# Moving a router's LayerNorm into the attention ahead of it, and its normalising to another engine

## The chip, the core and the metric

One Trainium2 chip; the program runs on one of its NeuronCores. The metric is the device time in microseconds (us) of one execution. All times below are in us unless marked ns. Engines: TensorE (PE, its weight load PEld), VectorE (DVE), ScalarE (ACT), GpSimd (POOL), and SyncE (SP), which here only starts transfers.

## The reference

Four layers on x of 4 x 512 x 256 float32, each an attention and a mixture of experts, both on LayerNorm(x) and both added to x:

```
x = x + L0_xcond(_layernorm(x), ctx, ...)      # 16 heads, 64 context keys per batch
x = x + L0_ffn(_layernorm(x), gate_w, w1, w2)  # top 2 of 8 experts, gelu
x = x + L1_xcond(...);  x = x + L1_ffn(...)    # router with bias; 8 routed and 2 shared, all dense
x = x + L2_xcond(...);  x = x + L2_ffn(...)    # attention local in 64 keys; router with bias, relu, capacity
x = x + L3_xcond(...);  x = x + L3_ffn(...)    # as layer 0; swiglu, capacity by a search
```

with `_layernorm(x) = (x - mean) / sqrt(var + 1e-5)`. A router multiplies the normalised tokens by a 256 x 8 matrix (plus a bias in layers 1 and 2), and takes the two best of the 8 logits of each token.

## The kernel before

x stays in SBUF as 16 tiles of 128 tokens by 256. Two tiles are a unit (8 units), four tiles a batch (4 batches). The program is a list of stages (`plan`): start, then for each layer attention, router, experts. Each stage gives each engine a piece of its instruction stream; engines run their streams in order and wait for each other only by semaphores. A semaphore wait on an engine holds back all that stands behind it on this engine.

**Attention** (`attention`, layers 0, 1 and 3; layer 2 has `local_attention`). SP loads four weight matrices and the biases, ACT and DVE split them into a high and a low part. Then a software pipeline over the 8 units: in step s (i from -1 to 4, k of 0 and 1, s = 2i + k - 1) the engines work at LayerNorm and transposing of unit s+3, queries of s+2, scores of s+1, the transposes of the probabilities of s, and values, output product and the update of x of s-1. `pipeline` writes out rounds -1, 0, 3 and 4; rounds 1 and 2 are a hardware loop (`Fori`). Of one step, as the prediction uses it: DVE sums exponentials and inverts (L727, L729), takes statistics (L744), makes the low part of the heads (L692), moments and variance (L754, L756), maximum and shift of the first tile's scores (L719, L721), normalises (L764), and the same for the second tile; POOL takes the power -1/2 (L466) and multiplies the probabilities by the inverse sums (L486); ACT copies transposed probabilities out of PSUM (L646), takes the exponential (L651), and makes the high parts (L661, L678, L683); PE transposes probabilities (L546), multiplies by values (L562), makes scores (L531, L534), queries (L577), and the output (L602, L604), which DVE adds to x (L787).

**Router** (`router`). It starts when all of x is updated. DVE does the statistics of a batch (L956, L959, L961), POOL the power (L878), DVE normalises four tiles (L969), PE transposes them into two PSUM banks (L913), ACT copies them to `route_xT` (L939), PE multiplies them by the router's weights (L901, bias L904): transposes of batch i+1 stand ahead of the logits of batch i. DVE then copies all logits at once (L975) and, in a long chain of small operations, picks experts and makes tables. The normalised tokens go to DRAM in one transfer of 2 MB (L870, layers 0, 2 and 3), from where the experts gather them. In layer 1, ACT's high parts of the dense weights stand behind the router's copies, and DVE's low parts ahead of the logit copy.

Lines that matter, from the router of before:

```python
for i in range(B):
    if i + 1 < B:
        moments_of(i + 1)
    v.wait_ge(*s_rstd(i + 1))
    for n in range(TPB * i, TPB * i + TPB):
        v.tensor_scalar(xn[:, n, :], x[:, n, :], moments16[:, n, 0:1], rstd16[:, n:n + 1],
                        ALU.subtract, ALU.mult).then_inc(s_norm.sem, 1)
```

Of the kernel before, what the change touches and what calls it, by code (L numbers as in the profile page):

```python
# [17 lines left out]
P = 128  # L18
# [36 lines left out]
ARENA = 15360  # L55
SEARCH_STEPS = PERIOD * ROUND_TRIPS
# [79 lines left out]
def build(nc, io, out, stages=8):  # L136
    with ExitStack() as ctx:
# [104 lines left out]


# [12 lines left out]
        w_parts = sb("w_parts", [P, 20480], FP32R)  # L256
        h_parts = sb("h_parts", [P, 8192], FP32R)
# [119 lines left out]
        def attention(L, x_before, x_here=None, mixture=None):  # L377
            load, add, s_comb = mixture or (None, None, None)

            LINKS = 4 + 2  # L380
# [71 lines left out]
            def gpsimd(g):  # L452
# [6 lines left out]
                def step(i, k):  # L459
# [29 lines left out]
                pipeline(g, step)  # L489

# [7 lines left out]
            def tensor(t_eng):  # L498
# [108 lines left out]
                pipeline(t, step)  # L607

# [3 lines left out]
            def scalar(a):  # L612
# [40 lines left out]
                def step(i, k):  # L653
# [25 lines left out]
                    if has(s + 3):  # L679
# [3 lines left out]
                        a.copy(flat(xnT[0]), bank(6)).then_inc(s_xhi.sem, 1)  # L683
                    if has(s + 1):
                        exp(s + 1, 1)

                pipeline(a, step)

            def vector(v):
# [41 lines left out]
                def step(i, k):  # L731
# [9 lines left out]
                    if has(s + 3):  # L741
                        u = s + 3
                        for n in range(2):
                            ch.add(v.bn_stats(stats[:, n, :], x_tile(2 * u + n)))  # L744
                    if has(s - 1):
                        v.wait_ge(*s_hhi(s))
                        low(flat(hT[1]), bank(4), flat(hT[0])).then_inc(s_hT.sem, 1)
                    if has(s + 3):
# [7 lines left out]
                        v.tensor_scalar(var_eps[:, 0:2], moments[:, 0:2, 1], EPS, None, ALU.add).then_inc(s_var.sem, 1)  # L756
                    if has(s + 1):
# [32 lines left out]
                def chain_before(s):  # L790


                    return 4 * upto(s + 3) + 2 * upto(s + 1)
# [7 lines left out]
                v.wait_ge(*s_x(TILES))  # L801

# [12 lines left out]
        route_xT = view(9216, 2, DC, SEQ)  # L815
        stats16, moments16 = view(0, TILES, 6), view(TILES * 6, TILES, 2)
        var_eps16, rstd16 = view(TILES * 8, TILES), view(TILES * 9, TILES)
        xn = view(11264, TILES, D)
        assert 11264 + TILES * D <= ARENA

# [27 lines left out]
        def router(L, weight, bias, x_before):  # L848
            nonlocal s_xn_out
            s_xn_out = signal("tokens_stored", 16 if L != 1 else 0)  # L850
            s_w = signal("route_weights", 16 * (2 if bias is not None else 1))
            s_ch = signal(f"route_chain{L}", 0)
            s_var, s_rstd, s_norm = signal("variance", B), signal("rstd", B), signal("route_normed", TILES)
            s_xT_ps, s_xT = signal("route_xT_in_psum", B), signal("route_xT", 2 * B)
            s_lg_ps, s_lg = signal("route_logits_in_psum", B), signal("route_logits", 1)
# [7 lines left out]
            def sync(sp):  # L863
                wait_all(sp, x_before)
                sp.dma_start(router_w[:, :, :], weight.rearrange("(c p) e -> p c e", p=P)).then_inc(s_w.sem, 16)
                if bias is not None:
                    sp.dma_start(router_b[:, :], bias.rearrange("(o e) -> o e", o=1)).then_inc(s_w.sem, 16)
                if L != 1:
                    sp.wait_ge(*s_norm(TILES))
# [1400 lines left out]
```

## Time and profile before

| | |
|---|---|
| three runs | 1993.4, 1998.76, 1999.66 us; median 1998.76 |
| the profiled execution | 2001.38 us, its span 1999.6 us |
| mean granted TensorE clock | 0.873 |
| busy share | PE 79%, DVE 72%, ACT 44%, POOL 25% |
| chain that ended last | PE 55%, DVE 19%, issue 11%, ACT 5%, POOL 4% |
| of it, by line | L901 3%, L913 2% (the router's products) |
| routers | start (x updated) at 169.6, 659.1, 1011.8 and 1521.3; logits copied at 195.8, 695.1, 1047.8 and 1547.5 |

The busy share is a mean over stages that differ; the rows of the next section show single stretches. A clock of 1.00 is 2.4 GHz, of 0.50 it is 1.2 GHz. In a timeline's row stand start, duration, engine, line, operation, output<-input, shapes, count, and in brackets the idle time before it with what ended it.

### The profile page before, as it was taken

What the parts mean: (1) busy time and instruction counts of PE and PEld (TensorE: products, weight loads), DVE (VectorE), ACT (ScalarE), POOL (GpSimd) and SP (SyncE); (2) the same over time, 40 slices, a digit from 0 to 9 for tenths busy, and PEclk for the clock granted to TensorE, in tenths of its full rate; (3) what the DMA queues carried; (4) which work ended last, traced back from release to release, by engine and by line L of the source; (5) the groups of instructions that cost most, each with busy time, mean ns of one, the idle gap of its engine ahead of it and who ended that gap; (6) DMA issues with size and microseconds to landing.
All of it is one profiled execution on the core that took longest, in us unless ns stands there. A gap on an engine that the chain in (4) does not pass through costs nothing.

```text
span 1999.6 us, 33308 instructions
## 1 busy us (share of the span) xinstructions
PE 1582.7 (79%) x10588; PEld 1466.3 (73%) x10588; DVE 1448.8 (72%) x2914; ACT 873.4 (44%) x1701; POOL 502.5 (25%) x596
## 2 busy tenths in 40 slices
PE   3887299997588788886772999994797289999993
PEld 3676299997477777775572999993686189999993
DVE  4874788885877466666437788876874679898985
ACT  2441266664244221222212676652442167676761
POOL 2421144442243000000001344431422113332320
PEclk8997599998799689997755999996997599999997
DMA  2001467773200200000013777743001356666754
GB/s 74 1 0 43 154 226 245 247 230 106 72 0 1 79 22 0 0 0 0 1 42 119 239 233 249 246 143 111 1 0 43 118 185 231 220 230 218 244 193 145
DMA packets 176547, 235.67 MB, mean 118 GB/s; under 512 B 18280, under 2 KB 120828, under 8 KB 176444
## 3 DMA queue, kind: packets, MB, share of 16 engines
q1 hardware_dynamic: 165212, 203.74, 31.9%
q0 software_dynamic: 11232, 30.69, 4.4%
q8 instruction: 49, 0.80, 0.2%
q14 instruction: 54, 0.44, 0.1%
HBM read 210.66 MB, written 23.72 MB: 117 GB/s over the span
## 4 chain that ended last, share of the span: by engine, by line
PE 55%; DVE 19%; issue 11%; ACT 5%; POOL 4%; DMA 3%; SPq 1%; DVEq 0%; POOLq 0%; ACTq 0%
PE psum L1399 11%; PE psum L1401 11%; PE psum L1400 11%; PE psum L1849 3%; PE psum L1850 3%; PE psum L1851 3%; PE psum L901 3%; POOL probs L486 3%; DVE x L1777 2%; PE psum L2059 2%; PE psum L562 2%; PE psum L913 1%; DVE w_parts L1641 1%; POOL kbd L493 1%; DVE h_parts L1665 1%
## 5 line engine op out<-in xcount | busy, mean ns | idle before, releaser
L1399 PE MATMUL psum<-xT_parts,w_parts 128*128 128x256 f32 x1024 | 300.4, 293 | 38.8 <-DVE xT_parts L1647 29.8
L1401 PE MATMUL psum<-xT_parts,w_parts 128*128 128x256 f32 x1024 | 297.0, 290 | 0.0
L1400 PE MATMUL psum<-xT_parts,w_parts 128*128 128x256 f32 x1024 | 297.0, 290 | 0.0
L1633 DVE TENSOR_TENSOR w_parts<-arena,w_parts 128x512 fp32r<-128x512 f32 x368 | 237.3, 687 | 67.3 <-ACT w_parts L1510 64.2
L1399 PE MATMUL psum<-w_parts,h_parts 128*128 128x256 f32 x936 | 272.3, 291 | 2.2 <-DVE w_parts L1641 2.2
L1401 PE MATMUL psum<-w_parts,h_parts 128*128 128x256 f32 x936 | 265.3, 283 | 0.0
L1400 PE MATMUL psum<-w_parts,h_parts 128*128 128x256 f32 x936 | 265.3, 283 | 0.0
L1510 ACT CAST w_parts<-arena 128x512 fp32r<-128x512 f32 x368 | 209.9, 623 | 113.2 <-DMA arena<-in_L_ffn_gate_w 38.7
L1399 PEld LDWEIGHTS psum<-xT_parts,w_parts 128*128 128x128 f32 x1024 | 204.4, 200 | 44.9 <-issue 20.5
L1400 PEld LDWEIGHTS psum<-xT_parts,w_parts 128*128 128x128 f32 x1024 | 204.4, 200 | 0.0
L1401 PEld LDWEIGHTS psum<-xT_parts,w_parts 128*128 128x128 f32 x1024 | 204.1, 199 | 0.0
L1641 DVE TENSOR_TENSOR w_parts<-arena,w_parts 128x512 fp32r<-128x512 f32 x276 | 178.2, 685 | 9.6 <-ACT w_parts L1521 9.1
L1399 PEld LDWEIGHTS psum<-w_parts,h_parts 128*128 128x128 f32 x936 | 179.8, 192 | 2.6 <-issue 2.4
L1521 ACT CAST w_parts<-arena 128x512 fp32r<-128x512 f32 x276 | 160.9, 632 | 44.2 <-PE psum L1401 40.9
L1400 PEld LDWEIGHTS psum<-w_parts,h_parts 128*128 128x128 f32 x936 | 180.2, 192 | 0.0
L1401 PEld LDWEIGHTS psum<-w_parts,h_parts 128*128 128x128 f32 x936 | 179.9, 192 | 0.0
L1383 POOL DMA_INDIRECT ys_scratch<-arena,rows_now x117 | 142.7, 1220 | 73.0 <-POOL rows_now L1379 53.3
L1665 DVE TENSOR_TENSOR h_parts<-arena,h_parts 128x512 fp32r<-128x512 f32 x220 | 150.0, 687 | 2.8
L1369 POOL DMA_INDIRECT arena<-xn_scratch,ids_now x117 | 131.1, 1121 | 72.5 <-POOL ids_now L1365 54.8
L486 POOL TENSOR_TENSOR probs<-probs,inverse 128x1024 f32<-128x1024 f32 x48 | 91.3, 1902 | 209.5 <-DVE inverse L729 209.5
L531 PE MATMUL psum<-kbd,qT 128*128 128x512 f32 (+1 forms) x288 | 98.3, 453 | 27.5 <-DVE probs L721 13.9
L1379 POOL COPY rows_now<-pair_rows 128x2 int32 (+3 forms) x69 | 25.3, 367 | 333.9 <-ACT arena L1588 232.8
(343 smaller groups left out, 3519.7 us busy)
## 6 DMA issues: line engine op xcount, KB each, us to landing
arena<-in_L_ffn_w SPq DMA_DIRECT2D x92, 512.0 KB, 4.8
arena<-in_L_ffn_W SPq DMA_DIRECT2D x92, 512.0 KB, 5.7
arena<-in_L_ffn_gate_w SPq DMA_DIRECT2D x46, 512.0 KB, 4.7
arena<-in_L_ffn_up_w SPq DMA_DIRECT2D x46, 512.0 KB, 5.8
arena<-in_L_ffn_down_w SPq DMA_DIRECT2D x46, 512.0 KB, 5.2
y_back<-ys_scratch SPq DMA_DIRECT2D x48, 256.0 KB, 3.8
xn_scratch<-arena SPq DMA_DIRECT2D x3, 2048.0 KB, 7.5
arena<-in_L_ffn_b SPq DMA_DIRECT2D x23, 128.0 KB, 3.7
```

What stands on the lines that cost most here:

```text
L486: g.tensor_tensor(p, p, inverse[n].unsqueeze(2).to_broadcast([P, HEADS, KEYS]), ALU.mult)\
L531: t.matmul(bank(c), qT[k % 2][za][:, c, n * P:(n + 1) * P], kbd[zb][:, c, bass.ds(b, 1), :].rearrange("p a n -> p (a n)"), start=(za, zb) ...
L1369: g.indirect_dma_start(out=x_rows[:, s.u, n, :], out_offset=None, in_=xn_rows, in_offset=bass.IndirectOffsetOnAxis(ap=ids_now[:, s.u, n:n ...
L1383: g.indirect_dma_start(out=ys, out_offset=bass.IndirectOffsetOnAxis(ap=rows_now[:, s.u, n:n + 1], axis=0), in_=y_rows[:, s.u, n, :], in_of ...
L1399: t_eng.matmul(o, ah, bh, start=first, stop=False)
L1400: t_eng.matmul(o, ah, bl, start=False, stop=False)
L1401: return t_eng.matmul(o, al, bh, start=False, stop=last)
L1510: a.copy(in_parts[m][s.u][0].rearrange("p c f -> p (c f)")[:, quarter(q)], raw_in[m][s.u][:, quarter(q)])\
L1521: a.copy(out_parts[s.u * lead][0].rearrange("p c o -> p (c o)")[:, q * 512:(q + 1) * 512], raw_out[s.u][:, q * 512:(q + 1) * 512]).then_in ...
L1633: ins = v.tensor_tensor(lo, raw_in[m][s.u][:, quarter(q)], hi.bitcast(FP32), ALU.subtract)
L1641: ins = v.tensor_tensor(lo, raw_out[s.u][:, part], hi.bitcast(FP32), ALU.subtract)
L1665: v.tensor_tensor(h_cols(s, 1, p), of, h_cols(s, 0, p).bitcast(FP32), ALU.subtract).then_inc(s_hsplit.sem, 1)
```

## The change

In layers 0, 1 and 3 the first part of the router (`RouterFront`) is issued from within the attention: in step s, statistics, variance, POOL's part and the normalising of unit s-2, and those of unit 7 behind the pipeline. The normalising is done by ACT as Identity(x * rstd + shift) with shift = -mean * rstd, which POOL computes in three operations. Transposes and logits of all four batches stand behind the pipeline on PE, with the banks 0, 1, 5, 6 and 2. Only one unit's statistics are held at a time. The loop of `pipeline` is written out. The router's weights are loaded ahead of the attention's weights. In layer 2 the same functions run where the router stood, per unit. The normalised tokens have a place of their own (over `h_parts`) and are stored in four transfers of 512 KB.

```diff
-                for i in (-1, 0):
-                    for k in range(2):
-                        step(i, k)
-                with eng.Fori(1, B - 1) as i:
-                    for k in range(2):
-                        step(i, k)
-                for i in (B - 1, B):
+                for i in range(-1, B + 1):
                     for k in range(2):
                         step(i, k)
...
                     wait_all(sp, x_before)
+                front.load(sp)
                 for n, k in enumerate("kvqo"):
...
+                    if has(s - 2):
+                        front.inverse(g, s - 2)
...
                 pipeline(g, step)
+                front.inverse(g, UNITS - 1)
...
                 pipeline(t, step)
+                t.wait_ge(*s_sub(TILES))
+                t.wait_ge(*s_pT(2 * TILES))
+                t.wait_ge(*s_q(UNITS))
+                t.wait_ge(*s_xT(UNITS))
+                for b in range(B):
+                    front.transposes(t, b)
+                    if b >= 1:
+                        front.logits(t, b - 1)
+                front.logits(t, B - 1)
...
                         a.copy(flat(xnT[0]), bank(6)).then_inc(s_xhi.sem, 1)
+                    if has(s - 2):
+                        front.normalise(a, s - 2)
                     if has(s + 1):
                         exp(s + 1, 1)
                 pipeline(a, step)
+                front.normalise(a, UNITS - 1)
+                for b in range(B):
+                    front.copy(a, b)
...
                             ch.add(v.bn_stats(stats[:, n, :], x_tile(2 * u + n)))
+                    if has(s - 2):
+                        v.wait_ge(*s_x(2 * (s - 2) + 2))
+                        front.statistics(v, ch, s - 2)
                     if has(s - 1):
                         v.wait_ge(*s_hhi(s))
...
                         v.tensor_scalar(var_eps[:, 0:2], moments[:, 0:2, 1], EPS, None, ALU.add).then_inc(s_var.sem, 1)
+                    if has(s - 2):
+                        ch.wait()
+                        front.variance(v, ch, s - 2)
                     if has(s + 1):
                         shift(s, k, 0)
...
                 v.wait_ge(*s_x(TILES))
+                ch = Chain(v, s_ch, chain_before(UNITS + 1))
+                front.statistics(v, ch, UNITS - 1)
+                ch.wait()
+                front.variance(v, ch, UNITS - 1)
```

The new functions:

```python
def variance(self, v, ch, u):
    v.wait_ge(*self.s_shift(u))
    v.memset(scrap[:, :], 0.0)
    for n in range(2):
        ch.add(v.bn_aggr(token_moments[:, n, :], token_stats[:, n, :]))
    ch.wait()
    v.tensor_scalar(token_var[:, 2 * u:2 * u + 2], token_moments[:, :, 1], EPS, None, ALU.add).then_inc(self.s_var.sem, 1)

def inverse(self, g, u):
    of = slice(2 * u, 2 * u + 2)
    g.wait_ge(*self.s_var(u + 1))
    g.tensor_scalar(token_shift[:, of], token_moments[:, :, 0], -1.0, None, ALU.mult).then_inc(self.s_rstd.sem, 1)
    g.tensor_tensor(token_rstd[:, of], token_var[:, of], neg_half[:, 0:2], ALU.pow).then_inc(self.s_rstd.sem, 1)
    g.wait_ge(*self.s_rstd(2 * u + 2))
    g.tensor_tensor(token_shift[:, of], token_shift[:, of], token_rstd[:, of], ALU.mult).then_inc(self.s_shift.sem, 1)

def normalise(self, a, u):
    a.wait_ge(*self.s_shift(u + 1))
    for m in (2 * u, 2 * u + 1):
        a.activation(xn[:, m, :], x[:, m, :], ACT.Identity, bias=token_shift[:, m:m + 1], scale=token_rstd[:, m:m + 1])\
            .then_inc(self.s_norm.sem, 1)
```

`statistics` is two `bn_stats` of a unit; `transposes`, `copy` and `logits` are those of before for a batch, but `transposes` waits once for the whole batch. The semaphores `route_variance`, `route_shift` and `route_rstd` are new. In layer 2:

```diff
+                if L == 2:
+                    for i in range(B):
+                        for u in (2 * i, 2 * i + 1):
+                            front.normalise(a, u)
+                        if i >= 1:
+                            front.copy(a, i - 1)
+                    front.copy(a, B - 1)
...
+                if L == 2:
+                    for u in range(UNITS):
+                        front.statistics(v, ch, u)
+                        ch.wait()
+                        front.variance(v, ch, u)
...
                 if L != 1:
-                    sp.wait_ge(*s_norm(TILES))
-                    sp.dma_start(xn_rows.rearrange("(t p) d -> p t d", p=P), xn[:, :, :]).then_inc(s_xn_out.sem, 16)
+                    for i in range(B):
+                        sp.wait_ge(*front.s_norm(TPB * i + TPB))
+                        sp.dma_start(xn_rows.rearrange("(t p) d -> p t d", p=P)[:, TPB * i:TPB * i + TPB, :],
+                                     xn[:, TPB * i:TPB * i + TPB, :]).then_inc(s_xn_out.sem, 16)
```

## Rows read from the trace of the kernel before

**Rows 1.** Timeline, end of layer 0's attention and its router.

```profile
168.84 0.75 DVE L787 TENSOR_TENSOR x<-x,psum 128x256 f32<-128x256 f32 x2 [2.03 <-PE psum L604]
...
174.04 1.94 PE L913 MATMUL psum<-ident,arena 128*128 128x128 f32 x8 [5.23 <-DVE arena L969]
...
176.02 1.07 ACT L939 COPY arena<-psum 128x512 f32<-128x512 f32 x2 [9.93 <-PE psum L913]
...
177.16 1.97 PE L913 MATMUL psum<-ident,arena 128*128 128x128 f32 x8 [1.18 <-DVE arena L969]
...
195.82 0.29 DVE L975 COPY arena<-psum 128x128 f32<-128x128 f32 x1 [13.08 <-PE psum L901]
```

**Rows 2.** Timeline, the routers of layer 1 and layer 2.

```profile
658.34 0.75 DVE L787 TENSOR_TENSOR x<-x,psum 128x256 f32<-128x256 f32 x2 [2.03 <-PE psum L604]
...
666.66 1.97 PE L913 MATMUL psum<-ident,arena 128*128 128x128 f32 x8 [1.19 <-DVE arena L969]
...
695.14 0.29 DVE L975 COPY arena<-psum 128x128 f32<-128x128 f32 x1 [2.60 <-PE psum L904]
...
1011.36 0.43 DVE L2171 TENSOR_TENSOR x<-x,arena 128x256 f32<-128x256 f32 x1 [1.01 <-ACT arena L2104]
...
1019.36 1.97 PE L913 MATMUL psum<-ident,arena 128*128 128x128 f32 x8 [1.19 <-DVE arena L969]
```

**Rows 3.** Windows, TensorE alone: stretch and length, busy (instructions), granted clock, DMA share, GB/s.

```profile
171.00:172.00 1.00, 0.00 (x0) 0.96 0.00 0
...
180.00:196.00 16.00, 15.79 (x75) 0.50 0.39 132
```

**Rows 4.** Timeline, one steady step of layer 0's attention.

```profile
101.41 0.74 DVE L744 BATCH_NORM_STATS2 stats<-x 128x6 f32 x2
...
103.08 0.69 DVE L692 TENSOR_TENSOR headsT<-psum,headsT 128x512 fp32r<-128x512 f32 x1 [0.94 <-ACT headsT L661]
...
103.70 0.18 DVE L754 BATCH_NORM_AGGREGATE moments<-stats 128x2 f32<-128x6 f32 x1
...
104.32 1.23 DVE L719 TENSOR_REDUCE top<-psum 128x16 f32<-128x1024 f32 x1 [0.18 <-PE psum L534]
...
105.69 1.22 DVE L721 TENSOR_TENSOR probs<-psum,top 128x1024 f32<-128x1024 f32 x1
...
107.39 1.07 ACT L651 ACTIVATE probs<-probs 128x1024 f32<-128x1024 f32 x1
...
112.12 1.09 PE L546 MATMUL psum<-ident,probs 128*128 128x128 f32 x8 [0.92 <-POOL probs L486]
...
112.49 1.06 ACT L651 ACTIVATE probs<-probs 128x1024 f32<-128x1024 f32 x1 [2.33 <-DVE probs L721]
```

**Rows 5.** Groups by line and form, whole span, of POOL and ACT.

```profile
L466 POOL TENSOR_TENSOR rstd<-var_eps,neg_half 128x2 f32<-128x2 f32 x24 | 16.8, 699 | 98.4 <-DVE var_eps L756 98.1
...
L1365 POOL COPY ids_now<-ids 128x2 int32 x36 | 14.3, 397 | 59.8 <-PE psum L1409 59.8
...
L889 POOL MEMSET arena<- 128x1 int32 x45 | 2.0, 98 | 0.1
...
L1560 ACT ACTIVATE arena<-psum,arena 128x256 f32<-128x256 f32 x128 | 54.1, 479 | 45.7 <-PE psum L1401 44.8 <-DVE h_parts L1665 0.6
...
L651 ACT ACT_TABLE_LOAD x1 | 1.3, 1283 | 0.0
```

**Rows 6.** Timeline of POOL, layer 0's attention.

```profile
110.08 1.90 POOL L486 TENSOR_TENSOR probs<-probs,inverse 128x1024 f32<-128x1024 f32 x1 [5.16 <-DVE inverse L729]
...
124.43 1.90 POOL L486 TENSOR_TENSOR probs<-probs,inverse 128x1024 f32<-128x1024 f32 x1 [5.28 <-DVE inverse L729]
...
138.58 1.90 POOL L486 TENSOR_TENSOR probs<-probs,inverse 128x1024 f32<-128x1024 f32 x1 [6.52 <-DVE inverse L729]
```

**Rows 7.** Timeline of the start; and line 296's instructions (ns: min/median/max, first and last start).

```profile
15.01 0.47 SPq L439 DMA_DIRECT2D w_raw<-in_L_xcond_Wv  x1
...
L296 POOLq EVENT_SEMAPHORE  x150: 17/17/17, 0.8 to 12.8; - x150
```

More of the change, by code:

```diff
@@ L846, in build, with __init__, load, statistics @@
         beside_router = {}
[L848 removed]
+        class RouterFront:
+            def __init__(self, L, weight, bias, pairs, logits_bank):
+                self.weight, self.bias, self.pairs, self.logits_bank = weight, bias, pairs, logits_bank
+                self.loads = 16 * (2 if bias is not None else 1)
+                self.s_w = signal("route_weights", self.loads)
+                self.s_var, self.s_shift, self.s_rstd = (signal(f"route_{k}", n * UNITS) for k, n in
+                                                         (("variance", 1), ("shift", 1), ("rstd", 2)))
+                self.s_norm = signal("route_normed", TILES)
+                self.s_xT_ps, self.s_xT = signal("route_xT_in_psum", B), signal("route_xT", 2 * B)
+                self.s_lg_ps = signal("route_logits_in_psum", B)
+            def load(self, sp):
+                sp.dma_start(router_w[:, :, :], self.weight.rearrange("(c p) e -> p c e", p=P)).then_inc(self.s_w.sem, 16)
+                if self.bias is not None:
+                    sp.dma_start(router_b[:, :], self.bias.rearrange("(o e) -> o e", o=1)).then_inc(self.s_w.sem, 16)
+            def statistics(self, v, ch, u):
+                for n in range(2):
+                    ch.add(v.bn_stats(token_stats[:, n, :], x[:, 2 * u + n, :]))
+            def variance(self, v, ch, u):
+                v.wait_ge(*self.s_shift(u))
+                v.memset(scrap[:, :], 0.0)
+                for n in range(2):
+                    ch.add(v.bn_aggr(token_moments[:, n, :], token_stats[:, n, :]))
[13 more added lines that the diff above has]
+                        .then_inc(self.s_norm.sem, 1)
+            def transposes(self, t, i):
+                if i >= 2:
+                    t.wait_ge(*self.s_xT(2 * i - 2))
+                t.wait_ge(*self.s_norm(TPB * i + TPB))
+                for j in range(TPB):
+                    for c in range(DC):
+                        ins = t.transpose(bank(self.pairs[i % 2][c])[:, j * P:(j + 1) * P],
+                                          xn[:, TPB * i + j, c * P:(c + 1) * P], ident[:, :])
+                ins.then_inc(self.s_xT_ps.sem, 1)
+            def copy(self, a, i):
+                a.wait_ge(*self.s_xT_ps(i + 1))
+                if i >= 2:
+                    a.wait_ge(*self.s_lg_ps(i - 1))
+                for c in range(DC):
+                    a.copy(route_xT[:, i % 2, c, :], bank(self.pairs[i % 2][c])).then_inc(self.s_xT.sem, 1)
+            def logits(self, t, i):
+                if i == 0:
+                    t.wait_ge(*self.s_w(self.loads))
+                t.wait_ge(*self.s_xT(2 * i + 2))
+                for j in range(TPB):
+                    o = bank(self.logits_bank)[:, (TPB * i + j) * E:(TPB * i + j + 1) * E]
+                    for c in range(DC):
+                        ins = t.matmul(o, route_xT[:, i % 2, c, j * P:(j + 1) * P], router_w[:, c, :], start=(c == 0),
+                                       stop=(c == DC - 1 and self.bias is None))
+                    if self.bias is not None:
+                        ins = t.matmul(o, ones_row[:, :], router_b[:, :], start=False, stop=True)
+                ins.then_inc(self.s_lg_ps.sem, 1)
@@ L849, in router @@
+        def router(L, front, x_before):
             nonlocal s_xn_out
-            s_xn_out = signal("tokens_stored", 16 if L != 1 else 0)
-            s_w = signal("route_weights", 16 * (2 if bias is not None else 1))
+            s_xn_out = signal("tokens_stored", 16 * B if L != 1 else 0)
             s_ch = signal(f"route_chain{L}", 0)
-            s_var, s_rstd, s_norm = signal("variance", B), signal("rstd", B), signal("route_normed", TILES)
-            s_xT_ps, s_xT = signal("route_xT_in_psum", B), signal("route_xT", 2 * B)
```

126 lines of the change are left out of this document (45 added, 81 removed).

## The prediction

> **What bounds the kernel now.** I began with the page's chain that ended last: TensorE has 55% of the span in it, VectorE 19%, and among its lines stand the router's logit products (L901, 3%) and transposes (L913, 2%), which the change moves. So the router lies on the path that sets the end. Then I took the timeline of the first router [rows 1]. The reader is to see that TensorE idles 5.23 up to 174.04, that is from 168.81, because VectorE must first do the statistics of two batches and normalise one; from the second transposing (177.16) it runs without a gap until VectorE's logit copy at 195.82, which waits for it. All that follows is serial. Layer 3 repeats these times from its own x; layers 1 and 2 have a bias and so more TensorE work [rows 2]. Then the windows [rows 3]: the clock, still granted in full (1.00 is 2.4 GHz) when the attention ends, falls at about 171.9, and the router's products run at 0.50 (1.2 GHz). Last I read one steady step of the attention [rows 4], where the change puts its new work.
>
> **The tail of layers 0, 1 and 3, after the change.** Statistics and normalising of seven of the eight units (256 tokens each) are done when the attention ends. TensorE can transpose batches 0 and 1 at once. But ACT's program has `normalise(7)` ahead of `copy(0)`, and the logits of batch 0 wait for `copy(0)`. So the path is the chain of the last unit, from the last update of x, which ends at 168.84 + 0.75 = 169.59 [rows 1]:
> - statistics of two tiles: 0.74, as L744, and 0.04 to start; moments and variance 0.44, from 103.70 to 0.18 before 104.32 [rows 4], and 0.04 to start;
> - GpSimd: multiply by -1, the power, a wait, a multiply. The power on 128x2 is 0.70 (L466). No row has these multiplies on GpSimd: from below the fills of 128x1 bound them at 0.10, from above the power, 0.70; nearest is the copy of 128x2, 0.40 [rows 5], between it and the fills I take 0.35. With 0.12 for two hand-overs (an estimate, of the size of the gaps between these rows) and 0.05 less for the overlap behind the first: 0.12 + 0.35 + 0.65 + 0.35 = 1.47;
> - ACT: two of 128x256. Nearest is L1560 with 0.48 (one pointer, from PSUM) [rows 5]; 1.05 for two with the start, bounds 0.8 and 1.2;
> - `copy(0)`, two of 128x512: 1.07 [rows 1], and 0.05.
>
> Sum: 169.59 + 0.78 + 0.48 + 1.47 + 1.05 + 1.12 = 174.5, where the logits start. From the end of the second transposing (177.16 + 1.97 = 179.13) to the copy the old run takes 16.7, four batches of logits and two of transposes; the same work remains. So the copy comes at 191.2 for 195.8: **-4.6** in layer 0, and -4.6 in layer 3. Layer 1: 659.09 + 4.9 + (695.14 - 668.63) = 690.5 for 695.14, **-4.65** [rows 2]. There ACT's casts of the dense weights stand behind `copy(3)` and come earlier with it, as their DMA has long landed. With both multiplies at 0.10 each tail is 0.5 better, at 0.70 it is 0.7 worse.
>
> By the Trainium skill (ScalarE: Activation LUTs, What ACT_TABLE_LOAD costs) the fixed part of an ACTIVATE grows with each pointer operand. An estimate from it for 256 elements and two pointers is 0.585, 1.08 for the overlapping pair; the 0.48 with one pointer fits it. Each tail would be 0.1 worse by it.
>
> **Layer 2.** Its router has no attention of this kind to hide in, but takes the new form: per unit, not per batch, with `variance(u)` waiting for the shift of unit u-1. One lap is GpSimd's 1.47 and VectorE's 0.50: 1.97. The second batch is normalised 0.78 + 0.48 + 3 x 1.97 + 1.47 + 1.05 = 9.7 after x's end (1011.36 + 0.43 = 1011.79); before, its transposing started at 1019.36, 7.6 after it [rows 2]. Behind it TensorE has no gap, so **+2.2**. With multiplies at 0.10 it is +0.1, at 0.70 +4.9. The tokens' store, now in four parts, ends long before the tables that its readers also wait for.
>
> **In the attention.** The work per unit is 0.74 and 0.44 on VectorE, 1.5 on GpSimd, 1.0 on ACT. It is new there and costs nothing, for these reasons [rows 4]. The statistics stand ahead of the low part of headsT, where VectorE idles 0.94. The variance stands ahead of L719, where it idles 0.18; so L719 is 0.28 late. Late next is L721, which then ends at 106.91 + 0.28 = 107.19; ACT's exponential starts only at 107.39, behind ACT's own copies, so 0.2 is left. TensorE's second scores wait for L721 too and come 0.28 later, but it idles 0.9 ahead of the next probabilities. ACT normalises in the 2.33 before its second exponential, GpSimd has 5.16 free before L486 [rows 6]. Were that cover gone, 0.28 in each of seven steps of three attentions would be 5.9.
>
> The loop of two rounds is written out. GpSimd's L486 has an interval of 14.35 where the loop turns back (110.08 to 124.43) and 14.15 in the next [rows 6]; 0.1 to 0.2 at each of three crossings is **-1.0** for three attentions (bounds 0 and -1.8).
>
> **Ahead of the attention.** `front.load` puts one DMA issue (two in layer 1) ahead of the weights on SP's queue, and that queue is on the path at the start of each attention: weights, biases, then ACT's casts. An issue takes 0.47 [rows 7]: 0.47 + 0.94 + 0.47 = **+1.9**. Three semaphores are new; 150 increments from 0.8 to 12.8 [rows 7] are 0.08 each, **+0.2**.
>
> **The clock.** Its fall came 3.1 after TensorE's last work in layer 0 (171.9 for 168.8) [rows 3]. After the change TensorE transposes until about 171.1 and waits for 174.5; with the same delay the fall comes at 174.2, and if it comes later, some of the first logits run at twice the speed. I take **-1.5** for three tails (bounds 0 and -4).
>
> **Sum.** -4.6 - 4.65 - 4.6 + 2.2 - 1.0 + 1.9 + 0.2 - 1.5 = -12.05. The profiled execution took 2001.38 (span 1999.6, 1.8 around it), 2.6 above the median of 1998.76. It would take 1989.3, and the median becomes **1986.7**. With the bounds of the multiplies over four routers (-3.6 and +4.8), the loop's and the clock's, the forecast's own range is 1980 to 1994. Under 0.3% (6 us) a measurement of this kernel cannot tell a difference from none.
>
> **Rivals.**
> 1. *The clock holds through the logits.* Sixteen products then take 2.0 for 3.2 and eight transposes 1.0 for 1.97 (about half, as the clock doubles): 4 x 1.2 + 2 x 0.9 = 6.5 more in layers 0 and 3 each, some 10 in layer 1, where the weights' casts and splits would then end last. That gives 1963.7. For it: TensorE's gap shrinks from 5.2 to 3.4. Against it: from 180 to 196 TensorE is busy 15.79 of 16 us with this very mix at 0.50 and does not rise [rows 3]; what does not bring the clock up hardly holds it. The Trainium skill (TensorE: Matmul & The Clock Gate, Why this matters for your kernels) says that keeping TensorE busy without long gaps holds the full clock; by that rule this rival wins. 8%.
> 2. *The cover is thinner, and the small multiplies cost as much as the power.* Layer 2 loses 2.7 more, each tail 0.7, each step of the attention 0.28: 1986.7 + 2.7 + 2.1 + 5.9 = 1997.4, no difference. For it: a slack of 0.2 is small. Against it: it takes both. 13%.
> 3. *VectorE paces the attention* (the other side). If the 1.18 of each unit were paid in full, 7 units in 3 attentions cost 25: 2011.5, slower. It decides once VectorE's idle time ahead of headsT and L719 and the slack behind L721 is under 1.18; the rows sum to 0.94 + 0.18 + 0.48 = 1.6. 6%.
> 4. *ACT's Identity is not in the table with Exp.* Then each unit has two table loads of 1.28 (L651's [rows 5]): 2.56 + 1.0 in a gap of 2.33 is 1.2 over, times 24 units: 2015.5. Against it: copies and exponentials alternate in all the attentions with a single load after the first. The Trainium skill (ScalarE: Activation LUTs, Table sets: the hidden batching unit) has identity in every set; the trace agrees as far as copies go. 3%.
>
> The forecast has 70%. Faster by over 0.3%: forecast and rival 1, less an edge, 0.77; within 0.3%: 0.14; slower: 0.09. For 8 in 10 the range leaves out rivals 1, 3 and 4 and the end of 2: 1977 to 1996.5.
>
> **What would show it.** The first logits 4.9 us behind the last update of x in three layers; intervals of 14.1 to 14.3 in the attention; the second transposing of layer 2 some 9.7 after x's end; the clock at 0.50 for most of the logits; GpSimd's multiplies near 0.35. I am wrong if the intervals grow by 0.3 or more, if a table load appears within the attention, or if the clock stays up.

## The result, and the profile after

The changed kernel took **1977.58 us** (median of 4, 1975.54 to 1979.44) beside 1998.08 for the kernel before (4 runs, 1993.4 to 1999.66): ratio 0.9901, 95% interval 0.9881 to 0.9921, so 20.5 us less. A second set gave 1977.31 (5 runs) against 1997.0 (20 runs), ratio 0.9895 (0.9877 to 0.9914). I had forecast 1986.7, 12.05 less, with a range of 1977 to 1996.5. The time is inside the range, at its low end; 8 us of gain came from somewhere the prediction did not look. That it still fell inside owes something to luck: the range left room for rivals, not for this.

First the places it did look at. The timeline of layer 0's tail in the changed kernel answers [rows 1] (start, duration, engine, line, operation, output<-input, count, idle time before it and what ended that):

```profile
169.40 1.91 PE L927 MATMUL psum<-ident,xn 128*128 128x128 f32 x16
169.60 0.75 DVE L814 TENSOR_TENSOR x<-x,psum 128x256 f32<-128x256 f32 x2 [1.66 <-PE psum L611]
170.38 0.75 DVE L897 BATCH_NORM_STATS2 token_rows<-x 128x6 f32<-128x256 f32 x2
...
171.72 0.21 POOL L910 TENSOR_SCALAR token_rows<-token_rows 128x2 f32<-128x2 f32 x1 [2.53 <-DVE token_rows L905]
171.89 0.71 POOL L911 TENSOR_TENSOR token_rows<-token_rows,neg_half 128x2 f32<-128x2 f32 x1
172.68 0.20 POOL L913 TENSOR_TENSOR token_rows<-token_rows 128x2 f32<-128x2 f32 x1
172.91 1.09 ACT L918 ACTIVATE xn<-x,token_rows 128x256 f32<-128x256 f32 x2 [2.59 <-POOL token_rows L913]
173.90 2.02 ACT L936 COPY route_xT<-psum 128x512 f32<-128x512 f32 x4
...
175.09 3.55 PE L945 MATMUL psum<-router_w,route_xT 128*128 128x8 f32 x16 [3.79 <-ACT route_xT L936]
...
192.12 0.29 DVE L1041 COPY arena<-psum 128x128 f32<-128x128 f32 x1 [20.50 <-PE psum L945]
```

x ends at 169.60 + 0.75 = 170.35. The last unit's statistics, three operations on GpSimd, two normalisations and a copy on ScalarE then follow one another, and the logits start at 175.09, 4.74 behind x (forecast: 4.9). From x to the logits' copy it is 21.77 where it was 195.82 - 169.59 = 26.23. The row to keep in mind is the last but one: TensorE had its 16 transposes done at 171.31 and then idled 3.79 for a copy that stands behind the normalisations in ScalarE's queue.

TensorE alone, by windows (stretch, length, busy with count, granted clock, DMA share, GB/s), for [rows 3]:

```profile
172.00:174.00 2.00, 0.00 (x0) 1.00 0.00 0
174.00:176.00 2.00, 0.91 (x5) 0.74 0.53 185
...
180.00:192.00 12.00, 12.00 (x59) 0.50 0.00 0
```

The full clock lasted some 3 us longer than before, into the pause; nearly all logits still ran at 0.50 (1.2 GHz).

A steady step of the attention, for [rows 4], with GpSimd's rows for [rows 6]:

```profile
103.91 0.69 DVE L713 TENSOR_TENSOR headsT<-psum,headsT 128x512 fp32r<-128x512 f32 x1 [0.38 <-ACT headsT L677]
...
104.91 0.25 DVE L903 BATCH_NORM_AGGREGATE token_rows<-token_rows 128x2 f32<-128x6 f32 x2
105.19 0.17 DVE L905 TENSOR_SCALAR token_rows<-token_rows 128x2 f32<-128x2 f32 x1
105.27 1.22 DVE L740 TENSOR_REDUCE top<-psum 128x16 f32<-128x1024 f32 x1
...
110.89 1.90 POOL L492 TENSOR_TENSOR probs<-probs,inverse 128x1024 f32<-128x1024 f32 x1 [4.00 <-DVE inverse L750]
...
125.16 1.91 POOL L492 TENSOR_TENSOR probs<-probs,inverse 128x1024 f32<-128x1024 f32 x1 [4.13 <-DVE inverse L750]
...
139.32 1.90 POOL L492 TENSOR_TENSOR probs<-probs,inverse 128x1024 f32<-128x1024 f32 x1 [4.68 <-DVE inverse L750]
```

VectorE has the new work where it idled. The intervals of the multiplication by the inverse sums are 14.27 and 14.16 (14.35 and 14.15 in [rows 6]): nothing was pushed back. The groups of the new operations, for [rows 5] (count | busy, mean ns | idle before):

```profile
L910 POOL TENSOR_SCALAR token_rows<-token_rows 128x2 f32<-128x2 f32 x32 | 7.0, 220 | 96.2 <-DVE token_rows L905 96.2
L913 POOL TENSOR_TENSOR token_rows<-token_rows 128x2 f32<-128x2 f32 x32 | 6.3, 197 | 2.5
L918 ACT ACTIVATE xn<-x,token_rows 128x256 f32<-128x256 f32 x64 | 35.0, 595 | 23.9 <-POOL token_rows L913 23.9
```

Layer 0's attention has no load of a function table after 16.6, and layer 1's has one, at 521.3, where the kernel before has one at 523.9; the normalisations added none.

**Where the rest came from.** I set the same milestones of the two traces beside each other. The stretch from layer 3's logits' copy to the last instruction is 1996.67 - 1547.52 = 449.15 before and 1974.74 - 1538.58 = 436.16 after: **13.0 less in an expert layer whose code is the same in both**. VectorE's waits of before name the place (us in total, times, longest):

```profile
DVE tries L1145 <- issue: 12.3, 2, 6.2
```

"Issue" is time in which the engine waited for nothing that the profile shows. Line 1145 is the first VectorE operation of a turn of that layer's hardware loop (a loop whose instructions are stored once and run several times, here three turns, so two jumps back). The timeline of before at the first jump:

```profile
1736.45 0.17 DVE L1166 TENSOR_TENSOR limit<-limit,tries 128x8 int32<-128x8 int32 x1
1742.80 0.18 DVE L1145 TENSOR_TENSOR tries<-limit,arena 128x24 int32<-128x24 int32 x1 [6.19 <-issue]
```

and of after, where the two lines are L1232 and L1211:

```profile
1723.75 0.17 DVE L1232 TENSOR_TENSOR limit<-limit,tries 128x8 int32<-128x8 int32 x1
1724.50 0.18 DVE L1211 TENSOR_TENSOR tries<-limit,arena 128x24 int32<-128x24 int32 x1 [0.59 <-DVE limit L1232]
```

VectorE stood still for 6.19 and 6.10 at the two jumps of before, for 0.59 and 0.54 after. The chain that ended last has 5.87 and 5.78 of issue there before, and no issue over 0.4 in that stretch after. The DMA queues say what could be late. Before, from 1736 to 1743:

```profile
q14 instruction: 2, 0.02, 0.6%
```

that is two packets of an instruction queue, among transfers that kept the engines 99% busy until about 1741; after, from 1723 to 1726, the queue has none. The whole turn, from 1736.4 to 1832.2 before, says more:

```profile
q14 instruction: 5, 0.04, 0.1%
```

Each of the second and third turns of before brought five such packets of 8 KB; the same turns of after brought none. Over the whole run the queue has 54 packets before and 46 after. From this came the theory for the experiments: at the jump back VectorE's next instructions have to be fetched, behind the experts' weights, and whether that happens depends on **where the loop stands in VectorE's instruction stream**, which the change moved by adding instructions ahead of it.

### The profile page after: what moved, and what is told of

It reads as the page before. It is cut to its first block, busy times and chain, and to the rows that moved or that the text cites. A ratio compares the mean times of both kernels' runs of the same rounds, so it can differ in the third digit from the quotient of the medians.

```text
span 1977.7 us, 32950 instructions
## 1 busy us (share of the span) xinstructions
PE 1571.1 (79%) x10588; PEld 1455.7 (74%) x10588; DVE 1429.4 (72%) x2898; ACT 905.1 (46%) x1765; POOL 520.2 (26%) x676
## 3 DMA queue, kind: packets, MB, share of 16 engines
q0 software_dynamic: 11232, 30.69, 4.3%
## 4 chain that ended last, share of the span: by engine, by line
PE 62%; DVE 18%; ACT 6%; issue 5%; POOL 5%; DMA 3%; SPq 1%; DVEq 0%; POOLq 0%; ACTq 0%
PE psum L1465 12%; PE psum L1467 12%; PE psum L1466 12%; PE psum L569 3%; PE psum L1915 3%; PE psum L1916 3%; PE psum L1917 3%; PE psum L945 3%; POOL probs L492 2%; DVE sums L748 2%; PE psum L2125 2%; DVE x L1843 2%; PE psum L538 1%; PE psum L553 1%; ACT probs L667 1%
## 5 line engine op out<-in xcount | busy, mean ns | idle before, releaser
L1465 PEld LDWEIGHTS psum<-xT_parts,w_parts 128*128 128x128 f32 x1024 | 201.4, 197 | 39.1 <-issue 20.8
L1466 PEld LDWEIGHTS psum<-xT_parts,w_parts 128*128 128x128 f32 x1024 | 201.5, 197 | 0.0
L1467 PEld LDWEIGHTS psum<-xT_parts,w_parts 128*128 128x128 f32 x1024 | 201.2, 196 | 0.0
L538 PE MATMUL psum<-kbd,qT 128*128 128x512 f32 x288 | 98.4, 454 | 29.9 <-DVE probs L742 16.4
```

The costliest lines, as they stand in the source:

```text
L538: t.matmul(bank(c), qT[k % 2][za][:, c, n * P:(n + 1) * P], kbd[zb][:, c, bass.ds(b, 1), :].rearrange("p a n -> p (a n)"), start=(za, zb) ...
L1465: t_eng.matmul(o, ah, bh, start=first, stop=False)
L1466: t_eng.matmul(o, ah, bl, start=False, stop=False)
L1467: return t_eng.matmul(o, al, bh, start=False, stop=last)
```

## The experiments

Milestones of the profiled executions (us). "Tail" is from the last update of x to the logits' copy; "last layer" from layer 3's logits' copy to the end.

| kernel | x end, layer 0 | tail 0 | tail 1 | tail 3 | last layer | median | beside before |
|---|---|---|---|---|---|---|---|
| before | 169.59 | 26.23 | 36.05 | 26.22 | 449.15 | | |
| after | 170.35 | 21.77 | 30.69 | 21.78 | 436.16 | 1977.58 | 1998.08 |
| e1 | 168.77 | 26.23 | 36.05 | 26.24 | 437.98 | 1989.76 | 2000.02 |
| e2 | 170.03 | 26.23 | 36.06 | 26.22 | 435.68 | 1990.95 | 2000.02 |
| e3 | 171.48 | 20.86 | 31.60 | 20.75 | 442.96 | 1986.57 | 2000.02 |
| e4 | 170.26 | 21.57 | 30.73 | 21.77 | 437.43 | 1976.50 | 2000.02 |
| e5 | 169.67 | 15.05 | 25.54 | 16.55 | 436.89 | 1959.70 | 1998.37 |
| e6 | 170.29 | 20.93 | 31.52 | 20.63 | 437.68 | 1976.19 | 1998.37 |
| e7 | 170.22 | 8.73 | 23.97 | 12.65 | 436.86 | 1950.88 | 1998.37 |
| e8 | 170.24 | 12.82 | 23.39 | 8.55 | 437.54 | 1943.96 | 1998.37 |
| e9 | 169.58 | 26.23 | 36.05 | 26.23 | 436.93 | 1990.61 | 1997.00 |
| e10 | 169.35 | 26.23 | 36.38 | 26.23 | 449.95 | 1999.70 | 1997.00 |
| e11 | 170.84 | 21.77 | 31.59 | 20.68 | 436.87 | 1977.31 | 1997.00 |

### Does the place of the loop decide the stalls?

**e2_before_59**: before, with VectorE instructions added where it waits for the inputs.

```diff
         def vector(v):
+            for n in range(59):
+                v.memset(unused[:, n:n + 1], 0.0)
             v.wait_ge(*s_in(IN_DMAS * 16))
```

> The kernel before with 59 one-column memsets on VectorE in its first stage, while it waits for the inputs (done by 4 us of 15.5): no other instruction differs, and the last expert layer's loop stands where the changed kernel has it in VectorE's stream, counted in instructions. Theory A (place of the code): both stalls of 5.8 us at the turns of that loop are gone, and the time is 8 to 12 us less, 1986 to 1990 us. Theory B (timing of the transfers against the turns): nothing moves, 1997 to 2000 us, stalls as before.

Measured: 1990.95, ratio 0.9951 (0.9934 to 0.9969), 9.1 less. The wait at the loop's first operation, now L1148, has no issue left in it:

```profile
DVE tries L1148 <- DVE limit L1169: 3.7, 17, 0.6
```

The instruction queue has 45 packets instead of 54. Theory A held in its mechanism, with the time 1 us above its 1986 to 1990; 59 useless instructions made the kernel 9 us faster.

**e3_after_69**: the same edit in the changed kernel, with 69.

> The changed kernel with 69 one-column memsets on VectorE in its first stage, so that the last expert layer's loop stands 128 instructions behind the place it has in the kernel before. Theory A (place of the code, with a period of 128 instructions or less): the two stalls at the loop's turns come back, and the time is 8 to 12 us more than the changed kernel's, 1986 to 1990 us. Theory B (timing): as the changed kernel, 1976 to 1980 us, no stall.

Measured: 1986.57, ratio 0.9936 (0.9917 to 0.9956), 9.3 more than the changed kernel's 1977.31. Its waits of VectorE, and the queue on its page:

```profile
DVE tries L1214 <- issue: 11.4, 2, 5.8
```

```profile
q14 instruction: 57, 0.47, 0.1%
```

The stalls are back in the changed kernel. Theory A held again.

**e9_before_94** and **e10_before_119**: as e2, with 94 and 119 half-column memsets.

> The kernel before with 94 one-element-wide memsets on VectorE in its first stage. Theory A so far: stalls with 0 added (1.2 us from the kernel with 128 more, which stalls too) and none with 59 added. If the place of the loop's end inside a block of 128 instructions decides (125 of 128 in both that stall; 3, 48 and 56 in those that don't), 94 added put it at 91: the theory doesn't say on which side of the edge that lies; with an edge near the block's end there is no stall and the time is 1986 to 1991 us, with a wide zone the stalls stay, 1996 to 2000 us. Theory B (the number of added instructions doesn't matter, the stalls came and went with the timing) is dead if this and the next run fit one zone.

> The kernel before with 119 such memsets: the loop's end stands at 116 of a block of 128 VectorE instructions, 9 short of the place in the kernel before. If the zone in which the loop's turns stall reaches 9 instructions back from there, two stalls of 5.8 us and 1996 to 2000 us; if not, none and 1986 to 1991 us. The added memsets take 7 us of VectorE's first 15.5, in which it waits for the inputs.

Measured: e9 1990.61, ratio 0.9963 (0.9951 to 0.9974), no stall, 45 packets. e10 1999.70, ratio 1.0009 (0.9996 to 1.0022), 55 packets, and

```profile
DVE tries L1148 <- issue: 13.1, 2, 6.8
```

Between the two lie 25 memsets and 9.1 us. Counting VectorE's instructions in the program (jumps, waits and register operations among them), the loop's last instruction has moved against the kernel before by the following; the last column counts the 8 KB packets of the instruction queue from one jump back to the next:

| kernel | moved by | stalls | packets | in turns 2 and 3 |
|---|---|---|---|---|
| before | 0 | 12.3 in two | 54 | 5, 5 |
| e2 | 59 | none | 45 | 0, 0 |
| e1 | 61 | none | 45 | 1, 0 |
| e4 (also e8) | 73 | none | 46 | 0, 0 |
| after (also e5 to e7, e11) | 77 | none | 46 | 0, 0 |
| e9 | 94 | none | 45 | 0, 0 |
| e10 | 119 | 13.1 in two | 55 | 5, 5 |
| e3 | 146 | 11.4 in two | 57 | 5, 5 |

A turn is 307 instructions long, in the program and in the traces alike. With the program's branch labels counted as well, e1 moves by 40, e4 by 52, after by 56 and e3 by 125, and the others as in the table; which of the two is the place in memory isn't known, and both give the same groups. The expectations worked with other counts (6 for e1; e2 at after's place; e3 128 behind before; e4 8 instructions shorter, where it is 4), and the positions inside a block of 128 in those of e9 and e10 rest on them. What their measurements need is only that instructions were added: no stall from 59 to 94, stalls at 0, 119 and 146. So the place decides, and it decides again and again, not once. A period of 128 (119 and 146 are then -9 and 18) is my reading: it fits every kernel run and the packets of 8 KB, if an instruction has 64 bytes as in the compiled program, but no two kernels that stall lie exactly one period apart.

### The parts of the change

**e1_loop_out**: before, with only the attention's loop written out.

```diff
-                for i in (-1, 0):
-                    for k in range(2):
-                        step(i, k)
-                with eng.Fori(1, B - 1) as i:
-                    for k in range(2):
-                        step(i, k)
-                for i in (B - 1, B):
+                for i in range(-1, B + 1):
                     for k in range(2):
                         step(i, k)
```

> The kernel before with only the attention's pipeline loop written out on all engines (layers 0, 1, 3); the routers are the old ones. My sum of the change gave this 1.0 us less, so 1997.5 to 1998.5 us if the last expert layer stays as it was. The trace of the changed kernel showed 12.4 us less in the last expert layer, whose code is the same. Theory A (place of the code): VectorE's instructions ahead of that layer's hardware loop moved it in the instruction stream, and the two stalls of 5.8 us at its turns back are a fetch that depends on this place. This kernel moves the loop by 6 instructions against before, so the two stalls go or stay as the new place decides: about 1997 us if they stay, about 1985 to 1988 if they go. Theory B (timing): the stalls hang on when the layer's transfers meet the turn, which this kernel hardly moves: they stay, and the time is 1996 to 1999.

Measured: 1989.76, ratio 0.9951 (0.9933 to 0.9968); no stalls, with the loop of the experts moved by 61 instructions (not by the 6 of the expectation), and a time 1.8 us above the 1985 to 1988 forecast for that case. Against e2, where the place is also good, 1.2 less, within the spread of both, and layer 0's x 0.8 earlier than before's. Consistent with the forecast's 1.0, and no more than that. Had I run this alone, I would have credited ten us to the unrolling.

**e4_layer2_old**: after, with layer 2's router by batch again.

```diff
-                    for u in range(UNITS):
-                        front.inverse(g, u)
+                    for i in range(B):
+                        of = slice(i * TPB, (i + 1) * TPB)
+                        g.wait_ge(*front.s_var(i + 1))
+                        g.tensor_tensor(rstd16[:, of], var_eps16[:, of], neg_half[:, :], ALU.pow).then_inc(front.s_rstd.sem, 1)
...
-                    for u in range(UNITS):
-                        front.statistics(v, ch, u)
-                        ch.wait()
-                        front.variance(v, ch, u)
+                    moments_of(0)
+                    for i in range(B):
+                        if i + 1 < B:
+                            moments_of(i + 1)
+                        v.wait_ge(*front.s_rstd(i + 1))
+                        for n in range(TPB * i, TPB * i + TPB):
+                            v.tensor_scalar(xn[:, n, :], x[:, n, :], moments16[:, n, 0:1], rstd16[:, n:n + 1],
+                                            ALU.subtract, ALU.mult).then_inc(front.s_norm.sem, 1)
```

> The changed kernel with layer 2's router in its old form: moments by batch of 4 tiles, GpSimd's powers by batch, VectorE normalises. The traces put the new form 1.7 us behind the old one between the end of layer 2's x and the copy of its logits (I had predicted 2.2). Theory 1: the seconds lie on the path, so the time is 1.7 us less than the changed kernel's, 1974 to 1978 us, with the router's stretch 36.0 us again. Rival: the expert layer behind it gives them back (its transfers set its start), no difference. VectorE's stream ahead of the last expert layer's loop is 8 instructions shorter; if the place of the code decides the stalls there, they may come back, +9 to +12 us, and the stretch of the router alone is then the thing to read.

Measured: 1976.50, ratio 0.9879 (0.9856 to 0.9902). That router took 36.06 again, as before (36.05), where the changed kernel has 37.72; its transposes and the copy (the last x starts at 1004.45):

```profile
1009.32 1.94 PE L965 MATMUL psum<-ident,xn 128*128 128x128 f32 x8 [5.33 <-DVE xn L1068]
```

```profile
1040.93 0.29 DVE L1074 COPY arena<-psum 128x128 f32<-128x128 f32 x1 [22.90 <-PE psum L951]
```

So the new form costs 1.7 there. The total moved by 0.8 to 1.1, which these runs don't resolve from 1.7 or from nothing. The stalls stayed away.

**e6_weights_first**: after, with the router's load behind the attention's.

```diff
-                front.load(sp)
                 for n, k in enumerate("kvqo"):
...
+                front.load(sp)
                 if mixture:
```

> The changed kernel with the load of the router's weights issued behind the attention's weights and biases instead of ahead of them on SyncE's queue. The scaled keys of layer 0 came 1.76 us later in the changed kernel (27.66 to 29.42 us), and layer 1's attention was 1.9 us longer from its load to its end, where I had put 1.9 us for all three layers together. Theory 1: these lie on the path: 0.6 to 0.8 us back in layer 0 (the pipeline had made up 1.0 of the 1.76 from its loop written out), about 1.2 in layer 1, 0.5 in layer 3, in all 2 to 3 us less than the changed kernel, 1974.5 to 1976 us, and the keys of layer 0 at 27.7 us again. Rival: what delayed the keys is not this load (instruction fetches of the written-out loop, for one): no difference, 1976 to 1980 us, and the keys at 29.4 us.

Measured: 1976.19, ratio 0.9883 (0.9866 to 0.9901); 1.1 to 1.4 less than the changed kernel, not resolved. The keys came at 28.80, not at 27.7: the weights' splits were on time again, but VectorE's next wait had moved on.

```profile
25.06 0.68 DVE L713 TENSOR_TENSOR wo<-w_raw,wo 128x512 fp32r<-128x512 f32 x1
28.80 0.88 DVE L728 SCALAR_TENSOR_TENSOR kt<-psum,small,tau_q 128x256 f32<-128x256 f32 x2 [3.06 <-DMA x<-in_x]
```

Behind the weights stands the load of x in the same queue, and it became the late one. Theory 1 was wrong about the place: by this one trace, one more issue in this queue delays whatever is behind it, and what is behind it is waited for.

### The pause that the change left

**e5_copies_first**: after, with ScalarE's queue reordered behind the attention.

```diff
+                front.copy(a, 0)
+                front.copy(a, 1)
                 front.normalise(a, UNITS - 1)
-                for b in range(B):
-                    front.copy(a, b)
+                front.copy(a, 2)
+                front.copy(a, 3)
```

> The changed kernel with ScalarE's queue behind the attention in another order: the copies of the transposed batches 0 and 1 stand ahead of the last two normalisations instead of behind them. In the changed kernel TensorE ends the first 16 transposes at 171.3 us and waits until 175.1 for the copy of batch 0, which stands behind normalisations that wait for the last x. Theory 1: that wait is on the path of layers 0, 1 and 3, and the logits of batch 0 can start at about 172.0: 3.0 us less per tail, so 9 us less than the changed kernel, 1967 to 1971 us. Rival: with less pause TensorE's clock falls sooner or the transfers of the expert layer behind are the bound, and less than 3 us in all is seen, 1974 us or more.

Measured: **1959.70**, ratio 0.9803 (0.9779 to 0.9828): 17.6 to 17.9 less than the changed kernel, twice the 9 of theory 1.

```profile
168.72 1.91 PE L929 MATMUL psum<-ident,xn 128*128 128x128 f32 x16
...
171.01 1.92 PE L947 MATMUL psum<-router_w,route_xT 128*128 128x8 f32 x16 [0.38 <-ACT route_xT L938]
172.79 1.07 PE L929 MATMUL psum<-ident,xn 128*128 128x128 f32 x8
```

The logits start 1.34 behind x's end (169.67) instead of 4.74, which is 3.4. The tail is 6.7 shorter (5.2 in layers 1 and 3). The other 3.3 I put down to the clock: 16 products took 1.92 here and 3.42 at the low clock (180.24 in the changed kernel), 8 transposes 1.07 for 1.95. Work that starts earlier runs before the clock has fallen. The second half of the gain is a term that neither theory had.

**e7_early_transposes**: two batches of transposes inside the pipeline's last two steps, their copies ahead of the last normalisations.

```diff
+                    if s == UNITS - 1:
+                        t.wait_ge(*s_q(UNITS))
+                        t.wait_ge(*s_xT(UNITS))
+                        front.transposes(t, 0)
                     if has(s):
                         transpose_probs(s, 0)
...
+                    if s == UNITS:
+                        t.wait_ge(*s_sub(TILES))
+                        front.transposes(t, 1)
                     if has(s - 1):
                         u = s - 1
                         t.wait_ge(*s_hT(u + 1))
```

> The changed kernel with the transposes of batch 0 ahead of the probabilities' transposes of the pipeline's last but one step, those of batch 1 between the last product with the values and the last output product, and ScalarE's copies of both ahead of the last normalisations. Both places are stretches in which TensorE waits for 1.0 and 1.4 us in layer 0. Behind the last output product there are then left 2 batches of transposes and 4 of logits, 4 x 3.42 + 2 x 1.95 = 17.6 us cold, from 169.4 us on: the logits' copy at about 187 us instead of 192.1. Theory 1: 5 us less per tail, 15 us less in all, 1961 to 1965 us. Rival: the transposes in the pipeline push its last steps back by what they take (1 us each), and the gain is 3 us per tail as by the reordered copies alone, 1967 to 1971 us.

Measured: **1950.88**, ratio 0.9766 (0.9743 to 0.9789), 26 less than the changed kernel and 10 below the 1961 to 1965 forecast. Layer 0's x ended at 170.22, as before: the transposes fill pauses and push nothing back. Part of the tail's 13.0 less is the pause, part the transposes, and again much is clock.

**e8_all_three**: e7, e6 and e4 in one kernel.

> The early transposes, the attention's weights ahead of the router's, and layer 2's router in its old form, in one kernel. By theory 1 of each: 15 + 2.5 + 1.7 us less than the changed kernel, 1957 to 1961 us. If the transposes in the pipeline push its last steps back: 1963 to 1967 us.

Measured: **1943.96** (1940.94 to 1947.82), ratio 0.9723 (0.97 to 0.9746). This is the fastest kernel of the study, 2.8% below the kernel before and 13 below the 1957 to 1961 forecast. It also shows how loose the clock is. TensorE by windows in layer 0, e7 first:

```profile
165.00:170.00 5.00, 4.47 (x36) 1.00 0.18 61
170.00:172.00 2.00, 2.00 (x21) 1.00 0.00 0
172.00:174.00 2.00, 1.73 (x17) 1.00 0.00 0
174.00:176.00 2.00, 1.99 (x18) 1.00 0.58 205
176.00:178.00 2.00, 2.00 (x20) 1.00 0.17 57
178.00:180.00 2.00, 0.91 (x6) 0.54 0.00 0
```

and e8, whose TensorE program is the same up to here:

```profile
165.00:170.00 5.00, 4.47 (x36) 1.00 0.18 62
170.00:172.00 2.00, 2.00 (x21) 1.00 0.00 0
172.00:174.00 2.00, 2.00 (x15) 0.67 0.00 0
174.00:176.00 2.00, 2.00 (x11) 0.50 0.58 204
```

Up to 172 they agree to the instruction. Then the clock falls at 172.7 in e8 (0.67 over two us) and at 178.2 in e7; the tails are 12.82 and 8.73. In layer 3 it is the other way round, 8.55 in e8 and 12.65 in e7.

**e11_after_again**: after once more, 5 rounds.

> The changed kernel once more, with more rounds, beside the kernels above: 1976 to 1980 us. The two pairs that differ only in the loop's place (before with 59 added against this one, both without stalls; before against the changed kernel with 69 added, both with them) gave 13.4 us each for the change itself; this run is to fix the first of them: 11 to 15 us less than the kernel before with 59 added. Against the kernel before 20 to 23 us.

Measured: 1977.31 (1976.78 to 1978.42). Now the change can be priced without the place of the loop. With no stalls: 1990.95 (e2) and 1990.61 (e9) against 1977.31, **13.6 and 13.3 less**. With stalls: 1999.70 (e10) against 1986.57 (e3), 13.1; and before against e3, on one chip, 13.4 (2000.02). The changed kernel was 19.7 below before in this set (ratio 0.9895), just under the 20 to 23 expected. The place is worth 9.1 (e9 to e10, on one chip), 9.1 (e2 to before, on one chip) and 9.3 (after to e3). Against before's own 1997.0 in e9's set the difference is 6.4, so its size is known to 3 us or so; in every pair the sign is clear.

## Why the prediction was nearly right, step by step

Two things make up the 20.5. The last layer's stalls are worth 9.1 to 9.3, and what the prediction was about 13.1 to 13.6, for a forecast of 12.05. The two add up to 2 more than the 20.5, which is within what the pairs differ by. So the mechanism forecast was right and its size nearly so, and the total was 8 off by a term that the sum did not have. Of the profiled executions, e2 and e9 (old routers) against after and e11 (new), all without stalls, differ by 11.4; this is how it divides:

| step of the sum | forecast | measured |
|---|---|---|
| tail of layer 0 | -4.6 | 26.23 to 21.77: -4.5 |
| tail of layer 1 | -4.65 | 36.05 to 30.69 and 31.59: -5.4, -4.5 |
| tail of layer 3 | -4.6 | 26.22 to 21.78 and 20.68: -4.4, -5.5 |
| clock, three tails | -1.5 | inside the tails: -0.6 over the three (-14.4 for -13.85) |
| layer 2's router | +2.2 | +1.7 |
| written-out loop, issues ahead of the weights | -1.0 + 1.9 | +1.6 from start or logits' copy to x's end, three layers (0.8, -0.2, 1.0), each uncertain by 1 |
| semaphores | +0.2 | not seen by itself |
| last expert layer | 0 (not in the sum) | -9, by its place |

**The tails.** The chain behind the last x went as written: 4.74 for 4.9. The multiplies on GpSimd took 0.20 to 0.22, not 0.35; it was the nearest row, the copy at 0.40, that misled me, and the true price lies nearer the fill of 0.10. ScalarE's pair took 1.09 for 1.05.

**Layer 2.** The second batch was transposed 9.24 behind x, not 9.7; with the multiplies at 0.2 the lap is shorter, and +2.2 became +1.7. (The sum's own terms give 9.7 - 7.6 = 2.1.)

**In the attention.** Nothing was lost, as argued. The rival in which VectorE paces the attention fell with the intervals, the table loads with the trace.

**Ahead of the attention.** Layer 0's keys came 1.76 later, of which I had 0.47; the pipeline then made up 1.0. One of the four weight issues took 1.10 for its usual 0.47. In total the two terms were 0.7 too kind, which is no more than their scatter.

**The clock.** The outcome was right and the argument was not. I held rival 1 (the clock holds through the logits) against the row in which this mix ran 15.79 of 16 us at 0.50 and did not rise: what does not bring the clock up hardly holds it. (Rival 1's own terms, 4 x 1.2 + 2 x 0.9, give 6.6, not 6.5.) In e7 the same mix ran at 1.00 from 171 to 178. What the rows show is a fall that comes some us after the attention's dense products, at 171.9 in before, 175.0 in after, 172.7 in e8 and 178.2 in e7, and work placed ahead of it is done in little more than half the time. The Trainium skill (TensorE: Matmul & The Clock Gate, Why this matters for your kernels) says that keeping TensorE busy without long gaps holds the full clock. By that rule e8 should have held it; there TensorE was busy for all of 170 to 174, and it fell. What decides the moment stays open.

**What was missing.** The sum had no term for the last expert layer, because the change touches nothing in it. The 5.87 and 5.78 of "issue" stood in the chain that ended last of the kernel before. I had read its total (issue 11%) and not its places.

**What stays open.** That the stall is a fetch of instructions rests on the packets of the instruction queue (five per turn where it stalls, none or one where it doesn't) and on its dependence on the place; that a busy DMA makes the fetch so long is argued, as no run had the jump with idle DMA engines. The last layer's stretch fell by 13.0 from before to after and from e10 to e9, but by only 6.1 from e3 to e11, where the medians give 9.1 to 9.3; a single trace is that uncertain. Before also had a clock of 0.60 from 1611 to 1618 in the last layer, where after has 1.00. This isn't the old kernel's own: e11, which is after once more, has 0.50 from 1603 to 1606. The stalls take 11.2 more of VectorE's time in the trace, and 9 of the total.

## What to carry to other kernels

When a change adds or removes instructions ahead of a long hardware loop, look at the engine's wait at each jump back in both traces; a stall of "issue" there can be worth more than the change, and dummy instructions in an idle stretch ahead of it tell its price. Compare versions that are both free of it before crediting either. And when a chain of work has been moved, read who stands behind whom in the queue that ends it: two copies ahead of two normalisations gave almost as much as the whole change.

## What the runs showed of the hardware

- VectorE stood still for 5.6 to 6.8 us at both jumps back of a loop of 307 instructions in three placements, and for 0.6 in the others. In the first 4.5 us of the first stall of before the DMA engines were 99% busy. TensorE stayed busy through the stall itself (6.30 of 6.30 us from 1736.5) and paid later (16.94 of the 20 us from 1740, at a clock of 0.91; in e9, without the stall, 19.81 at 1.00).
- Where the stalls occurred the instruction queue moved 54 to 57 packets in the whole run, elsewhere 45 or 46; from one jump back to the next it moved five there, and elsewhere none, once one.
- TensorE's clock fell at moments 5.5 us apart behind the same instructions (172.7 and 178.2), so one tail has a price of 8.7 or 12.8 us in one execution or another.
- A multiply on 128x2 on GpSimd took 0.20 to 0.22 us where the power took 0.71.
